# Two graph-attention layers on eight cores: another order of TensorE's masks, value products and counts

## What was changed

The two halves of `use` are joined: TensorE masks two tiles, uses four, masks two. Then it counts the four tiles that were just used, where before it counted eight after every second four. In layer 0 the first four of a group isn't counted at once, but together with the second.

```diff
-            def use_pair(k):
-                for i in range(QUADS // 2 if k >= 0 else 0):
+            def use_quad(k):
+                for i in range(QUADS if k >= 0 else 0):
                     use(k + i)
 
-            def use_quad(k):
-                use_pair(k)
-                use_pair(k + 2)
-
-            def count_quads(k):
-
-                if k >= 0 and k // QUADS % 2 == 1:
+            def count_quad(k):
+                if k < 0:
+                    return
+                n, jt = divmod(k, T)
+                if n < G and jt == 0:
+
+                    return
+                if n < G and jt == QUADS:
                     count(k // QUADS - 1)
-                    count(k // QUADS)
+                count(k // QUADS)
...
-                use_pair(k - QUADS)
+                use_quad(k - QUADS)
                 fill(k + 2)
                 fill(k + 3)
-                use_pair(k - QUADS + 2)
...
-                count_quads(k - QUADS)
+                count_quad(k - QUADS)
...
                     use_quad(k)
-                    count_quads(k)
+                    count_quad(k)
                     spread_u(LAST)
             use_quad(STEPS - QUADS)
-            count_quads(STEPS - QUADS)
+            count_quad(STEPS - QUADS)
```

## The program it belongs to

```python
scores = (Wh @ a1)[:, None] + (We @ a2)[None, :]
e = jnp.where(scores > 0, scores, ALPHA * scores)
e = jnp.where(adj > 0, e, NEG_BIG)
attention = jax.nn.softmax(e, axis=1)
h_prime = attention @ entity_embs + item_embs
x = _layernorm(x + elu(h_prime))
...
e = leaky_relu(src[:, None] + dst[None, :], 0.2)
attention = softmax(where(adj > 0, e, NEG_INF), axis=1)
x = _layernorm(x + elu(attention @ Wh))
```

## Where the time went without the edit

| Stretch, us | TensorE busy, us | VectorE busy, us | ScalarE busy, us | granted TensorE clock |
|---|---|---|---|---|
| 60 to 100 | 38.03 of 40 | 23.23 | 23.19 | 0.96 |
| 100 to 150 | 49.53 of 50 | 43.44 | 34.56 | 1.00 |
| 150 to 200 | 49.76 of 50 | 42.70 | 34.64 | 1.00 |
| 200 to 250 | 49.53 of 50 | 43.42 | 33.56 | 1.00 |
| 250 to 300 | 49.77 of 50 | 42.89 | 35.61 | 1.00 |
| 300 to 340 | 36.79 of 40 | 29.88 | 23.60 | 0.91 |
| 340 to 390 | 33.31 of 50 | 27.98 | 17.66 | 0.83 |

### Its profile

The page is one execution under the profiler, slowest core; times in us unless marked ns, Lnnn a source line. Parts: engine busy times, 40 slices in busy tenths (PEclk is TensorE's granted clock), DMA queues, the critical chain, the costliest instruction groups (busy, mean ns, idle before and its releaser), DMA issues.

```text
span 389.6 us, 5523 instructions; the slowest of 8 cores (384.4 to 389.6 us)
## 1 busy us (share of the span) xinstructions
PE 335.7 (86%) x1917; PEld 85.8 (22%) x1918; DVE 285.5 (73%) x533; ACT 214.2 (55%) x363; POOL 161.8 (42%) x248
## 2 busy tenths in 40 slices
PE   3223699899999999999999999999999989869790
PEld 2101112222222222222222222222222212211330
DVE  3540895555798698888969888896987876783725
ACT  0020445556568577657767765776677636643540
POOL 8840000020258375735837673463737623630001
PEclk9999859989999999999999999999999969997986
DMA  8999999999937993994997499100000000000000
GB/s 170 185 169 190 198 176 173 171 171 175 172 72 144 151 153 48 177 147 77 156 158 134 66 176 158 34 3 0 0 3 0 2 1 0 2 0 0 3 0 13
DMA packets 5995, 37.28 MB, mean 96 GB/s; under 512 B 720, under 2 KB 1104, under 8 KB 1744
## 3 DMA queue, kind: packets, MB, share of 16 engines
q0 software_dynamic: 4608, 33.56, 52.0%
q1 hardware_dynamic: 1360, 3.38, 3.3%
HBM read 70.35 MB, written 0.13 MB: 181 GB/s over the span
## 4 chain that ended last, share of the span: by engine, by line
PE 53%; DVE 20%; issue 13%; DMA 11%; ACT 1%; POOL 1%; POOLq 0%; DVEq 0%
PE acc L1148 24%; PE sums L1161 13%; DVE score L809 13%; PE score L1130 8%; DMA edges<-in_adj_dram 7%; DMA x<-in_nodes_dram 4%; PE sums L1102 3%; PE acc L1121 2%; PE acc L1187 1%; DVE heights L771 1%; ACT probs L521 1%; DVE u_wide L786 1%; DVE u_whole L778 1%; DVE heights L767 1%; PE acc L1102 1%
## 5 line engine op out<-in xcount | busy, mean ns | idle before, releaser
L809 DVE SCALAR_TENSOR_TENSOR score<-s_row,nd_col,edges 128x512 f32<-128x512 f32 x288 | 224.9, 828 | 46.9 <-ACT probs L521 39.1
L521 ACT ACTIVATE probs<-score,d_col 128x512 f32<-128x512 f32 x288 | 182.2, 686 | 61.3 <-PE score L1130 57.3
L1148 PE MATMUL acc<-probs,values 128*64 128x512 f32 x576 | 162.4, 645 | 0.0
L1130 PE MATMUL score<-u_rows,ones_b 32*128 32x512 bf16 x288 | 65.1, 395 | 14.4 <-DVE score L809 11.5
L1161 PE MATMUL sums<-probs,den_ones 128*9 128x512 f32 x576 | 73.6, 631 | 0.0
L1130 PEld LDWEIGHTS score<-u_rows,ones_b 32*128 32x128 bf16 x288 | 15.8, 91 | 124.8 <-DVE score L809 68.9
L334 POOL DMA_DIRECT2D edges<-in_adj_dram x32 | 17.9, 569 | 56.1 <-DVE score L809 55.3
L1148 PEld LDWEIGHTS acc<-probs,values 128*64 128x64 f32 x576 | 29.5, 138 | 34.6 <-issue 31.6
L386 POOL TENSOR_TENSOR tmp_a<-value_sum,dens 128x256 f32<-128x256 f32 x7 | 7.4, 1061 | 56.8 <-issue 33.5
L1102 PE MATMUL sums<-edges,guard_weights 128*8 128x512 bf16 x224 | 15.3, 413 | 13.0 <-DMA edges<-in_adj_dram 10.3
L1161 PEld LDWEIGHTS sums<-probs,den_ones 128*9 128x9 f32 x576 | 12.8, 93 | 53.9 <-issue 53.2
(11 more groups left out here) (190 smaller groups left out, 271.6 us busy)
## 6 DMA issues: line engine op xcount, KB each, us to landing
edges<-in_adj_dram POOLq DMA_DIRECT2D x32, 1024.0 KB, 24.1
values<-in_entities_dram SPq DMA_DIRECT2D x1, 1024.0 KB, 7.2
nodes_T_sb<-in_nodes_T_dram SPq DMA_DIRECT2D x8, 128.0 KB, 7.8
x<-in_nodes_dram SPq DMA_DIRECT2D x1, 896.0 KB, 13.7
x<-in_nodes_dram SPq DMA_DIRECT2D x1, 128.0 KB, 17.5
out_dram<-values SPq DMA_DIRECT2D x1, 128.0 KB, 1.7
w_sb<-n_weights_of_layers_dram SPq DMA_DIRECT2D x1, 98.0 KB, 2.1
```

The costliest lines, as they stand in the source:

```text
L521: nc.scalar.activation(probs[:, k % PROBS, :], score[k % BANKS][:, :], ACT.Exp, bias=d_col[:, layer_of(n), jt:jt + 1], scale=BIG).then_inc ...
L809: dve.scalar_tensor_tensor(out=score[k % BANKS][:, :], in0=s_row[:, n % 2, :], scalar=nd8_col[:, layer_of(n), jt:jt + 1], in1=edges[:, edg ...
L1130: pe.matmul(score[k % BANKS][:, :], ones_b[r:r + QUAD, :], u_rows[r:r + QUAD, m % 2, :], start=False, stop=True, skip_group_check=True).th ...
L1148: ins = pe.matmul(acc[m % 2][h:h + HALF, :], values[layer_of(n)][:, jt, :], probs[:, k % PROBS, :], start=k < first_step(m) + 2, stop=k >= ...
```

## A guess before measuring

TensorE was taken to set the pace from 100 to 300 us, with VectorE at 87%. Saving 0.8 us per group gave 7 us over nine groups, cut to some 5 us: 384.8 us, range 380.5 to 389.5.

## On the chip

The kernel now needs 3.9% less time.

The changed kernel takes 374.14 us (median of 4 runs, 373.62 to 379.22) against 389.74 us before (median of 4), a ratio of 0.961 with a 95% interval of 0.952 to 0.971. The profiled core spans 372.6 us (389.6 before).

A forecast was written before the change was run, and what follows sets the result against it.

The forecast's parts named there:

- the sum: Per group of 32 tiles, joined uses about -1.25 us, extra count blocks about +0.45 us: -0.8 us, 7 us over nine groups.
- a faster TensorE only waits: In every group's stretch where VectorE makes the next bounds and is the chain; with the late part, leaves some 5 of 7 us.
- the part after 330 us: There TensorE waits for VectorE's scores; with the bounds stretches, a reason to take less than 7 us, some 5 us.
- The way to a slower kernel that was feared: Uses wait for exponentials or masks for scores, clock falls: 2 us lost in six middle groups, about 397 us; chance 0.10.
- masks at shorter intervals: Longest gap between mask pairs falls from 3.2 to 2.2 us, feeding ScalarE and VectorE more evenly; no gain priced.

## Looking back

### Why the prediction was right in direction and three times too small

**The main cause.** TensorE works its queue in order, and in each group there is a stretch in which VectorE, which writes scores and makes the next bounds, sets the pace. Before, TensorE had too little to do there: it waited 0.70 us, and a count of eight tiles that needed nothing from VectorE stood behind the stretch. Counts of four come nearly twice as often, so one more falls inside the stretch and fills the wait: with the counts split alone TensorE's waits in a middle group are gone, and the group takes 33.36 us instead of 33.70 although TensorE has 0.36 us more to do. The joining of the uses then takes entries (places where TensorE goes over from one kind of matmul to another) out of the whole group without opening the wait again: 32.15 us. Each half gives about half: with the uses joined and counts by eight the kernel took 381.5 us, with the counts split and uses in pairs 381.2 us, with both 374.1 us, against 389.8 us before. In a middle group they help each other: 0.78 us and 0.34 us alone, 1.55 us together. Of the 15.6 us, entries give about 7 us if each of the nine groups saves the 0.84 us worked out below (an estimate), the waits of 0.70 us in five middle groups 3.5 us, and TensorE's shorter waiting for scores in the ninth group 2.8 us on the profiled cores; some 2 us are not assigned, and part of what the start gave stays open, as told below.

**What the sum had right.** The forecast priced a joined block of four uses at 0.16 us less than two pairs and the split counts at about 0.45 us more per group, together -0.8 us in a group of 32 tiles. The traces show 2 x 1.01 - 1.87 = 0.15 us and 2 x 0.98 - 1.84 = 0.12 us for each of three more count blocks, so 8 x 0.15 - 3 x 0.12 = 0.84 us. That term was right. The Trainium skill, TensorEngine Tiling (Array Packing), section Key Properties, says that changing the tiling mode, not just the tile, drains TensorE. Masks, uses and counts load weights of other shapes here (32x128, 128x64 and 128x9), and the trace agrees that an entry has a price, of the size above; that the price is this drain is not shown.

**The step that failed.** The forecast said that where VectorE is the chain, "a faster TensorE only waits", and took 2 us off the sum of 7 us for that and for the part after 330 us. It gave no price to the wait that the split counts could fill. The measured group fell by 1.55 us, 0.71 more than the entries give, and this is the old wait of 0.70 us. The groups can be added up from block times and waits on the profiled cores:

| Kernel | TensorE's work in a middle group, us | its waits, us | group, us |
|---|---|---|---|
| before | 33.00 | 0.70 | 33.70 |
| uses joined alone | 30.9 | 2.0 | 32.92 |
| counts split alone | 33.36 | 0 | 33.36 |
| the change | 32.15 | 0 | 32.15 |
| the change, four masks in a row | 29.7 | 3.3 | 32.99 |

The last row takes the change's 32.15 us less eight times the 0.31 us that a joined row of masks saves. The stretch in which VectorE makes the bounds, from the first masks after the transposes to the broadcast of the new bounds, shows it. Busy times in it, first of the kernel before, then of the change (the stretch, its length, then busy us and instructions of TensorE, its weight loads, VectorE, ScalarE, GpSimd; granted clock, transfer share, GB/s):

```profile
234.92:249.15 14.23, 13.99 (x68) 3.14 (x67) 13.08 (x27) 10.05 (x17) 7.08 (x7) 1.00 0.72 117
```

```profile
131.28:145.30 14.02, 14.02 (x76) 3.35 (x75) 12.61 (x26) 9.46 (x16) 7.52 (x9) 1.00 0.98 176
```

It is hardly shorter, 14.23 and 14.02 us, but TensorE does 76 matmuls in it instead of 68: twelve tiles counted, where it had been eight. With the uses joined alone the same stretch takes 13.81 us, though TensorE's work in it, without its waits, is only 12.3 us (13.5 before): 1.2 us less work made it 0.4 us shorter. So most of what a faster TensorE saves in such a stretch is lost, as the forecast said; what it missed is that work from outside can be moved in. With that work inside, the pace passes to TensorE: in the changed kernel the chain of work that ended last stays on it from 105 to 303 us.

**The second miss: layer 1.** The forecast counted on nothing after 330 us, since VectorE's scores set the pace there. The stretch after the ninth group's rows fell from 36.8 to 32.9 us, and TensorE's waits for scores in it from 5.0 to 2.2 us; in the changed kernel:

```profile
309.90:342.80 32.90, 30.22 (x150) 7.48 (x147) 27.39 (x52) 20.08 (x36) 14.76 (x22) 0.90 0.00 0
PE score L1130 <- DVE score L809: 2.2, 3, 1.5
```

With the counts split in the ninth group alone it fell to 34.05 us; there VectorE was busy for the same 26.36 us as before and TensorE waited 1.5 us for scores. It is the same mechanism where the waits are largest.

**The way to a slower kernel that was feared.** Waits in every group and a fallen clock did not come: TensorE waits for nothing from 100 to 300 us, and the granted clock is 1.00 there. A near relative shows how close it lies. With the four masks in one row TensorE had 2.5 us less to do per group, waited 3.3 us, and the kernel took 382.3 us.

**What was given back.** On the profiled cores the stretch from the first use to the second group's rows fell from 32.9 to 26.8 us, partly because the full clock came back at 52.98 instead of 60.38 us (granted 1.00 from 53 to 61 us, where it was 0.63 from 55 to 61 us before). The next stretch grew from 26.6 to 30.9 us: TensorE waited longer for the edges, the tiles of the adjacency that come from memory (13.6 us in the first 100 us, 10.3 before), and the granted clock from 80 to 100 us was 0.83 instead of 1.00. In all the kernels that were run, the third group's rows came at a median of 102 to 105 us, at 102.4 under the change and 104.8 before, so the start as a whole gave some 2.4 us. Why the clock came back earlier was not tried by itself, so the cause of this part stays open.

**Two rivals.** That counting earlier frees the buffers of exponentials sooner isn't it: the count that an exponential waits for stands, in TensorE's own order, ahead of the mask that the same exponential waits for, and between 100 and 300 us the list of waits has exponentials waiting for masks alone, before and after. The other is that masks at shorter intervals make VectorE quicker; the forecast named this without a price, and put the longest gap between masks at 3.2 us before and 2.2 us after. On the profiled cores the longest gap in a middle group is 4.22 us before and 2.74 us after, but VectorE's bound work is no quicker for it. Its first and last step in the stretch shown above, first of the kernel before, then of the change:

```profile
236.74 0.17 DVE L818 TENSOR_REDUCE raw_dens<-acc 128x4 f32<-128x16 f32 x1
244.44 0.75 DVE L786 TENSOR_TENSOR u_wide<-u_whole,u_wide 128x16 bf16<-128x16 f32 x1
```

```profile
133.10 0.17 DVE L818 TENSOR_REDUCE raw_dens<-acc 128x4 f32<-128x16 f32 x1
141.15 0.75 DVE L786 TENSOR_TENSOR u_wide<-u_whole,u_wide 128x16 bf16<-128x16 f32 x1
```

Both begin 1.82 us after the stretch does, and the last step starts 7.70 us later before and 8.05 us later under the change. In the ninth group with its counts split the bound work took 14.74 us, against 14.76. With the four masks in a row the waits that the list names stand before the fourth mask; whether such bunching also slows VectorE is not shown (its bound work took 7.72 us there).

### What to carry to other kernels

Where an in-order engine is paced by another for part of a loop, look for work in its queue that needs nothing from the pacing engine, and cut it into pieces small enough that one falls into that part; the piece's added entry price (0.12 us here) is paid back by the wait that it fills. Add up block times per loop before pricing a change: the list of waits named 0.24 us per group where the starts showed 0.70. A change that only removes work from such an engine can lose more than half of its gain to waits (the joining alone removed 2.1 us per group, and the group became 0.78 us shorter), so try the two together.

### What the runs showed of the hardware that was not expected

Four masks in a row take 0.33 us, hardly more than two (0.32 us): each reads another 32 partitions. The estimate of 0.53 us came from a row of four in layer 1 just after a wait, where the last of them may have waited too. The Trainium skill, TensorEngine Tiling (Array Packing), section Key Properties, says that different tiles of the array can work in parallel, and this row agrees with it.
